# First attention in natural layout, shared expert with stationary weights

## The edit

In the first attention a step now holds the same 128 query columns of both batches. The query and key weights are block-diagonal, so that one set of three products makes the queries of both batches, and another the keys; the scores are six products a step, each on the 64 partitions of one batch. GpSimd multiplies the probabilities by the reciprocal of their row sum, two operations a step. After the transposes V is the stationary operand (64 columns) and the transposed probabilities the moving one (128 columns), and the output comes out in the layout of x, so that VectorE's normalisation of the output and the transposes back are gone. In the shared expert the gate and up weights are stationary and 512 tokens move; the activation comes out transposed already, two chunks are summed in PSUM by the down product, and the gathered rows are weighted and added by VectorE instead of ScalarE and GpSimd.

```diff
-        Qst = XNTh[:, 0:4].rearrange("p (u b) h t -> p u b (h t)", u=2)
-        Khi = XNTh[:, 4:8].rearrange("p (u b) h t -> p u b (h t)", u=2)
-        Klo = XNTl[:, 0:4].rearrange("p (u b) h t -> p u b (h t)", u=2)
+        QKh, QKl = [x[:, 0:4].rearrange("p (w u) h t -> p w u (h t)", w=2) for x in (XNTh, XNTl)]
...
+        def p_rows(n, b):
+
+            return PT[:, n % 2, 3, :] if b else Pb[:, n % 2, 0, :]
...
+            def normalise_a(base, p, n):
+
+                gp.wait_ge(a_rs, count(base, p, STEPS, n + 1))
+                gp.tensor_tensor(p_rows(n, 0), p_rows(n, 0), rsums[:, 2 * n:2 * n + 1].broadcast_to([P, D]),
+                                 op=ALU.mult).then_inc(a_norm, 1)
+                gp.tensor_tensor(p_rows(n, 1), p_rows(n, 1), rsums[:, 2 * n + 1:2 * n + 2].broadcast_to([P, D]),
+                                 op=ALU.mult).then_inc(a_norm, 1)
+
+            def pair_a(base, p):
+                for n in range(STEPS):
+                    normalise_a(base, p, n)
+                    if n == 1 and p + 2 < PAIRS:
+                        ctx_high(base, p + 2)
+                    if n == 1 and p == PAIRS - 1:
+                        make_rstd(1, 0)
+
...
-            for t in range(PAIRS):
-                gp.wait_ge(d_weighted, TOP_K * (t + 1))
-                gp.tensor_tensor(back_rows[0][:, t, :], back_rows[0][:, t, :], back_rows[1][:, t, :],
-                                 op=ALU.add).then_inc(d_both, 1)
...
+            def exponentials(base, p, n):
+                for b in range(2):
+                    act.wait_ge(a_max, count(base, p, 2 * STEPS, 2 * n + b + 1))
+                    if p or n >= 2:
+                        act.wait_ge(a_tr, count(base, p, 2 * STEPS, 2 * n + b - 3))
+                    s_bank = 2 * (n % 2) + b
+                    act.activation(p_rows(n, b), bank(s_bank), ACT.Exp, bias=neg_max[:, s_bank:s_bank + 1],
+                                   accum_out=sums[:, 2 * n + b:2 * n + b + 1]).then_inc(a_exp, 1)
...
+            def reciprocals(base, p, n):
+                dve.wait_ge(a_exp, count(base, p, 2 * STEPS, 2 * n + 2))
+                dve.reciprocal(rsums[:, 2 * n:2 * n + 2], sums[:, 2 * n:2 * n + 2]).then_inc(a_rs, 1)
+
+            def evacuate(base, p, n):
+                dve.wait_ge(a_tr, count(base, p, 2 * STEPS, 2 * n + 1))
+                if p or n >= 2:
+                    dve.wait_ge(a_pv, count(base, p, STEPS, n - 1))
+                dve.tensor_copy(PT[:, n % 2, 0, :], bank(4)).then_inc(a_ptD, 1)
...
+                    if n == 2 and p + 1 < PAIRS:
+                        normalised(base, p + 1)
+                    if n + 2 < STEPS:
+                        maxima(base, p, n + 2)
+                    elif p + 1 < PAIRS:
+                        maxima(base, p + 1, n + 2 - STEPS)
                     if p:
-                        if j == 1:
-                            outputs(base, p - 1)
-                        if j == 6:
+                        if n == 0:
                             residual(base, p - 1)
-                        if j == 7:
-                            m = numbers(base, p - 1)[0]
-                            statistics(m(0), a_x, m(1))
-                    if p + 1 < PAIRS:
...
+            def add_routed(t):
+                dve.wait_ge(returned[t], 16 * TOP_K)
+                dve.wait_ge(d_y, PAIRS + HALF_TILES)
+                for c in range(TOP_K):
+                    if c:
+                        dve.wait_ge(d_both, t + 1)
+                    last = dve.scalar_tensor_tensor(X[:, t, :], back_row(c, t), topw[:, t, c:c + 1], X[:, t, :], ALU.mult,
+                                                    ALU.add)
+                    last.then_inc((d_both, d_sum if t < HALF_TILES else d_routed)[c], 1)
+
+            def activated(k, q):
+                g = SHARED_UNITS * k + q
+                dve.wait_ge(d_th, g + 1)
+                dve.scalar_tensor_tensor(TH2, TH2, 1.0, bank((q + k) % 2), ALU.add, ALU.mult).then_inc(d_a1, 1)
+                dve.wait_ge(d_a1, g + 1)
+                dve.wait_ge(d_u, g + 1)
+                if q:
+                    dve.wait_ge(d_ah, g)
+                    dve.wait_ge(d_al, g)
+                dve.tensor_tensor(A22, bank(2 + (q + k) % 2), TH2, op=ALU.mult).then_inc(d_act, 1)
+
+            def act_low(k, q):
+                dve.wait_ge(d_ah, SHARED_UNITS * k + q + 1)
+                dve.tensor_tensor(Al2[:, (q + k) % 2, :], A22, Ah2[:, (q + k) % 2, :].bitcast(F32),
+                                  op=ALU.subtract).then_inc(d_al, 1)
+
+            def add_shared(k, t):
+                dve.wait_ge(d_acc, PAIRS * k + t + 1)
+                if k and t >= HALF_TILES:
+                    dve.wait_ge(d_routed, t - HALF_TILES + 1)
+                dve.scalar_tensor_tensor(X[:, t, :], bank(4 + t % HALF_TILES), 0.5, X[:, t, :], ALU.mult,
+                                         ALU.add).then_inc(d_sum if k and t >= HALF_TILES else d_y, 1)
+
...
-            def queries(base, p, b):
-                n, _, m = numbers(base, p)
-                if b:
-                    pe.wait_ge(a_q, m(1))
-                elif p:
-                    pe.wait_ge(a_v, n(0))
-                pe.wait_ge(a_cl, n(1))
-                three(bank(QV), wqk_h[:, 0, b, :], wqk_l[:, 0, b, :], CTXh[:, p % 2, :], CTXl[:, p % 2, :], True,
+            def queries(base, p):
+                if p:
+                    pe.wait_ge(a_v, count(base, p, 1, 0))
+                pe.wait_ge(a_cl, count(base, p, 1, 1))
+                three(bank(QKV), wqk_h[:, 0, :], wqk_l[:, 0, :], CTXh[:, p % 2, :], CTXl[:, p % 2, :], True,
                       True).then_inc(a_qps, 1)
 
-            def keys(base, p, b):
...
+            def scores_of(base, p, n):
+
+                u = p % 2
+                if n == 0:
+                    pe.wait_ge(a_q, count(base, p, 1, 1))
+                    pe.wait_ge(a_k, count(base, p, 1, 1))
+                if p or n >= 2:
+                    pe.wait_ge(a_exp, count(base, p, 2 * STEPS, 2 * n - 2))
+                at = slice(n * P, (n + 1) * P)
+                terms = ((QKh, QKh), (QKh, QKl), (QKl, QKh))
+                for k, (q, key) in enumerate(terms):
+                    for b in range(2):
+                        last = pe.matmul(bank(2 * (n % 2) + b), q[half[b], 0, u, at], key[half[b], 1, u, :],
+                                         start=(k == 0), stop=(k == 2))
+                last.then_inc(a_score, 1)
+
+            def turn(base, p, n):
+
+                if p or n:
+                    pe.wait_ge(a_ptD, count(base, p, STEPS, n))
+                    pe.wait_ge(a_ptA, count(base, p, STEPS, n))
+                for b in range(2):
+                    pe.wait_ge(a_norm, count(base, p, 2 * STEPS, 2 * n + b + 1))
+                    for sc in range(HC):
+                        last = pe.transpose(bank(4 + b)[:, sc * P:(sc + 1) * P], p_rows(n, b)[:, sc * P:(sc + 1) * P],
+                                            ident[:, :])
+                    last.then_inc(a_tr, 1)
+
...
+            def attend(base, p, n):
+
+                pe.wait_ge(a_ptD, count(base, p, STEPS, n + 1))
+                pe.wait_ge(a_ptA, count(base, p, STEPS, n + 1))
+                if n == 0:
+                    pe.wait_ge(a_v, count(base, p, 1, 1))
+                    if p:
+                        pe.wait_ge(a_x, count(base, p, 1, 0))
                 for sc in range(HC):
+                    for b in range(2):
+                        last = pe.matmul(bank(PV)[half[b], n * P:(n + 1) * P], Vs[:, p % 2, sc, half[b]],
+                                         PT[:, n % 2, b, sc * P:(sc + 1) * P], start=(sc == 0), stop=(sc == HC - 1))
                 last.then_inc(a_pv, 1)
...
-            def back(base, p):
-
-                pe.wait_ge(a_o, numbers(base, p)[0](1))
-                for tc in range(HC):
-                    last = pe.transpose(bank(4 + p % 2)[:, tc * P:(tc + 1) * P], Osb[:, p % 2, tc, :], ident[:, :])
-                last.then_inc(a_ot, 1)
...
+                more = p + 1 < PAIRS
+                turn(base, p, 0)
+                scores_of(base, p, 2)
+                if more:
+                    queries(base, p + 1)
+                if p:
+                    attend(base, p - 1, 3)
+                turn(base, p, 1)
+                scores_of(base, p, 3)
+                attend(base, p, 0)
+                if more:
+                    keys(base, p + 1)
+                turn(base, p, 2)
+                attend(base, p, 1)
+                if more:
+                    scores_of(base, p + 1, 0)
+                turn(base, p, 3)
+                if more:
+                    scores_of(base, p + 1, 1)
+                    values(base, p + 1)
+                attend(base, p, 2)
...
+            def gate_up(k, q):
+                v = (q + k) % 2
+                if k:
+                    pe.wait_ge(r_wlg, SLOT_TILES + q % 2 + 1)
                 else:
```

(205 more changed lines are left out.)

279 lines of the change are left out of this document (62 added, 217 removed).

## The program it belongs to

```python
x = x + _L0_xattn_ref(_layernorm(x), ctx, Wq, bq, Wk, bk, Wv, bv)   # 16 batches, attention over the 512 columns
x = x + _L0_ffn_ref(...)                                            # low-rank adapters
x = x + _L1_xattn_ref(...)                                          # grouped-query attention
x = x + _L1_ffn_ref(_layernorm(x), gate_w, w_gate_up, w_down, shared_w_gate_up, shared_w_down)

# _L0_xattn_ref, per batch b (c = 64 rows, t, s = 512 columns, d = 64)
q = einsum('dc,bct->btd', Wq, ctx) + bq
k = einsum('dc,bct->bdt', Wk, ctx) + bk[None, :, None]
attention = softmax(einsum('btd,bds->bts', q, k), axis=-1)
v = einsum('oc,bct->bto', Wv, x) + bv
out = einsum('bts,bsc->bct', attention, v)

# _L1_ffn_ref, 1024 tokens, 16 experts of width 128, top 2, and a shared expert of width 512
g_s, u_s = split(x2 @ shared_w_gate_up.T, 2)
shared_out = (silu(g_s) * u_s) @ shared_w_down.T
combine = top-2 of softmax(x2 @ gate_w.T), normalised
moe_out = sum over experts of combine * ((silu(g) * u) @ w_down)
out = moe_out + shared_out
```

## Where the time went without the edit

| what | us |
|---|---|
| median of 3 runs (lowest, highest) | 586.01 (583.41, 586.81) |
| the profiled execution: its time / its span | 582.32 / 580.5 |
| TensorE busy, 30 to 200 us of the span (first attention and adapters) | 163.25 of 170 |
| VectorE, ScalarE, GpSimd busy in the same stretch | 123.50, 97.24, 14.59 |
| TensorE busy, 260 to 380 us / 380 to 420 us / 420 to 460 us | 106.95 of 120 / 35.39 of 40 / 31.66 of 40 |
| TensorE busy, 460 to 540 us / 540 us to the end | 64.43 of 80 / 34.72 of 41 |
| TensorE's pause ahead of the first transpose of `shared(0)`, up to 383.03 us | 5.98 |
| first and last issue of the dispatch by GpSimd | 381.50, 400.77 |

### Profiler output for the unedited kernel

The page is one execution under the profiler, slowest core; times in us unless marked ns, Lnnn a source line. Parts: engine busy times, 40 slices in busy tenths (PEclk is TensorE's granted clock), DMA queues, the critical chain, the costliest instruction groups (busy, mean ns, idle before and its releaser), DMA issues.

```text
span 580.5 us, 11348 instructions
## 1 busy us (share of the span) xinstructions
PE 501.8 (86%) x3734; PEld 432.4 (75%) x3734; DVE 406.3 (70%) x857; ACT 279.1 (48%) x618; POOL 199.7 (34%) x171
## 2 busy tenths in 40 slices
PE   0699999999988689999999967959878888886996
PEld 0499999999976477888887747859766666665995
DVE  5567777777767646777787767565767777777467
ACT  0466655666653244334445324212356666665162
POOL 3200000000060163333213305255266666665783
PEclk9999999999999999999999996779999999999899
DMA  6910000000990000000000000045769999995543
GB/s 181 382 68 2 1 0 0 0 0 0 324 398 4 0 1 2 1 2 0 0 0 0 0 2 0 1 163 199 260 212 377 349 351 377 355 353 208 163 127 146
DMA packets 32333, 72.70 MB, mean 125 GB/s; under 512 B 5168, under 2 KB 5680, under 8 KB 31920
## 3 DMA queue, kind: packets, MB, share of 16 engines
q1 hardware_dynamic: 23984, 55.64, 26.9%
q0 software_dynamic: 2560, 8.39, 4.4%
q10 hardware_dynamic: 5760, 8.30, 3.9%
HBM read 49.51 MB, written 22.81 MB: 125 GB/s over the span
## 4 chain that ended last, share of the span: by engine, by line
PE 68%; DVE 14%; issue 9%; ACT 6%; DMA 1%; POOL 0%; DVEq 0%; SPq 0%; ACTq 0%; POOLq 0%
PE banks L1181 9%; PE banks L1236 9%; PE banks L1183 8%; PE banks L1182 8%; PE banks L1355 5%; PE banks L1225 5%; DVE Wh L1145 3%; ACT SXh L698 3%; PE banks L1390 3%; PE banks L1218 3%; PE banks L1219 3%; PE banks L1376 2%; PE banks L1532 2%; DVE Vs L1166 2%; DVE Vs L1162 2%
## 5 line engine op out<-in xcount | busy, mean ns | idle before, releaser
L1236 PEld LDWEIGHTS banks<-Vs,PT 128*128 128x128 f32 x512 | 66.8, 191 | 5.0
L538 ACT ACTIVATE Pb<-banks,neg_max 128x512 f32<-128x512 f32 x64 | 44.0, 688 | 52.3 <-DVE neg_max L819 52.2
L1236 PE MATMUL banks<-Vs,PT 128*128 128x64 f32 x512 | 64.0, 268 | 0.0
L819 DVE TENSOR_REDUCE neg_max<-banks 128x1 f32<-128x512 f32 x64 | 43.9, 686 | 23.0 <-PE banks L1219 23.0
L483 POOL TENSOR_TENSOR Wl<-Pb,Wh 128x1024 fp32r<-128x1024 f32 x17 | 40.6, 2385 | 33.1 <-ACT Wh L694 33.1
L483 POOL TENSOR_TENSOR Wl<-PT,Wh 128x1024 fp32r<-128x1024 f32 x16 | 38.7, 2416 | 20.5 <-ACT Wh L694 20.5
L624 ACT ACTIVATE PT<-banks 128x512 f32<-128x512 f32 x32 | 19.1, 596 | 55.2 <-PE banks L1376 55.2
L446 POOL TENSOR_TENSOR XNTh<-KTh,block_mask 128x512 fp32r<-128x512 f32 x16 | 16.7, 1043 | 76.7 <-DVE KTl L938 76.7
L1181 PE MATMUL banks<-Wh,XNTh 128*128 128x256 f32 x128 | 38.9, 304 | 2.2 <-DVE Wl L1147 1.1
L369 POOL TENSOR_SCALAR var_eps<-mean_var 128x4 f32<-128x4 f32 x8 | 2.0, 256 | 110.8 <-DVE mean_var L762 110.8
L1183 PE MATMUL banks<-Wh,XNTl 128*128 128x256 f32 x128 | 38.5, 301 | 0.0
(11 more groups left out here) (214 smaller groups left out, 1521.5 us busy)
## 6 DMA issues: line engine op xcount, KB each, us to landing
Pb<-in_w_all SPq DMA_DIRECT2D x17, 512.0 KB, 5.7
xs<-zeros SPq DMA_DIRECT2D x8, 1024.0 KB, 14.2
PT<-in_w_all SPq DMA_DIRECT2D x16, 512.0 KB, 6.1
ys<-CTX ACTq DMA_DIRECT2D x31, 256.0 KB, 5.4
Pb<-in_w_all SPq DMA_DIRECT2D x17, 256.0 KB, 4.5
Pb<-xs SPq DMA_DIRECT2D x16, 256.0 KB, 5.7
PT<-in_w_all SPq DMA_DIRECT2D x16, 256.0 KB, 5.4
PT<-xs SPq DMA_DIRECT2D x15, 256.0 KB, 6.2
```

The lines of the kernel that those rows point to most:

```text
L538: act.activation(Pb[:, j % 2, 0, :], bank(j % 2), ACT.Exp, bias=neg_max[:, j % 4:j % 4 + 1], accum_out=sums[:, p % 2, 2 * tc + b:2 * tc + ...
L819: dve.tensor_reduce(neg_max[:, j % 4:j % 4 + 1], bank(j % 2), AX.X, ALU.max, negate=True).then_inc(a_max, 1)
L1236: last = pe.matmul(bank(4 + u)[:, tc * P + 64 * b:tc * P + 64 * b + 64], PT[:, j % 2, 0, sc * P:(sc + 1) * P], Vs[:, u, sc, half[b]], star ...
```

## Measured

The kernel now needs 3.3% less time.

The changed kernel takes 566.03 us (median of 4 runs, 564.43 to 567.41) against 586.04 us (4 runs). The ratio is 0.9665, with a 95% interval of 0.9623 to 0.9708: 3.35% faster, and the medians differ by 20.0 us. The profiled execution took 566.99 us, with a span of 565.1 us. That of the kernel before took 582.32 us, 3.7 us less than its median, so the two spans differ by 15.4 us only; differences between the two traces are used here stage by stage, and not added up to the 20.0 us.

The account below looks back on a forecast made before the run. TensorE was taken to bound the first attention. From 586 us the terms took 26 (attention), 4 (shared expert) and 3 (end), about 553; for stalls the forecast was 556 us, range 540 to 573.

Parts of the forecast that it names:

- TensorE bounds the first attention: First attention: TensorE's rows follow without a pause, about 18.3 us a pair of batches; after the change it alone allows 12 to 18.5.
- Products on half the rows or columns overlap: First attention, a pair: scores +2.2 us in series or -1.1 if halves overlap; attend between 0 and -3.3 us.
- With imperfect overlap I take 15 us: First attention: a pair of batches takes 15 us, 3.3 saved a pair, 26 us in all.
- GpSimd was judged by its busy time: First attention: GpSimd's eight products near 1.04 us each stay off the limit unless both engines slow one another.
- Stationary weights save little in the gate and up products: Shared expert: twelve 256-column products take 1.41 us, 0.117 each, already half of a 512-column product, so little is saved.
- The expert tiles still wait for the dispatch, so 4 us come through: Shared expert: transposes, half the adds into X and most of a 5.98 us pause go, but only 4 us are saved.
- The end saves about 3 us: End of the kernel: the change saves about 3 us there.
- The slower way: First attention: evacuation, reciprocal, slowed GpSimd products, transposes and attend in series, 5.3 us a step; 602 us; slower: chance 0.07.

## Looking back

### Why the change saved 20 us, and where the prediction was off

The change makes the kernel faster mainly because TensorE, which worked through the first attention without a pause, has less to do there: a pair of batches takes 16.36 us instead of 18.31. With the new attention alone the kernel took 574.6 us against 587.8 on the same chip, 13.2 us saved; with the new shared expert alone 578.7 us, 9.1 us saved, mainly because the expert tiles begin sooner behind the dispatch of the rows. The prediction was 556 us, with a range of 540 to 573 us that holds the measured 566.0. Its direction and its bound were right, but its parts were not: 26 us were forecast for the attention and 7 for the rest. That the range held is its width, and some luck, as the shared expert gave more than forecast where the attention gave half.

**TensorE bounds the first attention: right.** With GpSimd's multiplications left out (the probabilities then stay unnormalised) TensorE's pauses fall from 1.37 to 0.06 us a pair, and a pair takes 14.7 us, the bare length of its list; the kernel took 555.9 us against 587.8 for the kernel before.

**Products on half the rows or columns overlap: right at the good end.** The prediction gave the scores +2.2 to -1.1 us a pair and attend 0 to -3.3. They came out at -0.7 and -2.5: two score products of 512 columns on 64 partitions each take the time of one, so that six take 0.91 us, and sixteen attend passes take 1.02 us where eight narrow ones took 0.81. The Trainium skill, "TensorEngine Tiling (Array Packing)", section "When to Use Tiling", names both cases, a contraction of 64 and a swap of operands where the streamed side has 64 columns; the trace agrees with 0.91 us for six products.

**"With imperfect overlap I take 15 us" a pair: the step that failed.** This term was to save 26 us, and the new attention alone saved 13.2. A pair takes 16.36 us, which over eight pairs is 10.9 us more than forecast, and the adapters behind the attention give back another 2.0. Three things were left out.
- TensorE's transposes were taken as unchanged. They went from 2.85 to 4.45 us a pair, and stayed at 4.03 with GpSimd's multiplications left out; one wait instead of two ahead of them left that at 4.03. Two things stand in the traces. Where the form of the products changes, from 64 weight columns or 64 partitions to 128x128 or back, fourteen times a pair, the first weight load of a block no longer runs ahead of its first product; before, all had one form and no weight load waited at all from 62 to 152 us. And eight transposes now stand in a row: the first four take 0.44 us even behind products of their own form, where four with a 512-column product behind them took 0.35. An estimate from these figures puts 4 x 0.09 = 0.36 us of the 1.18 us a pair down to the row, and the rest to the changes of form. The Trainium skill, "TensorEngine Tiling (Array Packing)", section "Key Properties", says that a change of tiling mode drains TensorE; the trace agrees with the gaps of 0.2 to 0.4 us ahead of such loads. No run took the changes of form away, so this cause is read, not shown.
- GpSimd was judged by its busy time, and that was right: its products kept to 1.05 to 1.09 us each. But they stand in series, and they begin late, because VectorE computes the reciprocal behind an evacuation that needs the transposes of the step before. Leaving the products out gained 12.2 us (555.9 against 568.1, the changed kernel scaled to the same chip); only moving the reciprocal ahead of the evacuation, with GpSimd's work as it was, gained 4.9 us (563.2). VectorE's maxima kept their 0.68 us beside the products, so the two engines did not slow one another there.
- The end of the attention handed on less than it saved. The adapters begin 15.6 us earlier, but from there to the first transposes of the next attention it takes 33.1 us instead of 31.1. The change puts two 3.5 us subtractions of GpSimd behind the last step of the attention, and VectorE's layer normalisation, 0.53 us elsewhere, takes 3.29 us beside them (VectorE's timeline, then GpSimd's, of the changed kernel):

```profile
158.20 3.29 DVE L764 TENSOR_SCALAR XN<-X,mean_var,rstd 128x512 f32 x1 [0.28 <-issue]
```

```profile
157.78 7.01 POOL L457 TENSOR_TENSOR Wl<-Pb,Wh 128x1536 fp32r<-128x1536 f32 x2
```

The Trainium skill, "SBUF — State Buffer", section "SBUF: two separate sides", says that VectorE and GpSimd share a pair of ports as an exclusive lock; the trace agrees, as the subtraction started first and the 3.29 us end 0.3 us after it. The next normalisation, 1.09 us, ends 0.3 us after the second subtraction. Moving the subtractions was not tried.

In the traces of the changed kernel and of the one before, the lead is 13.6 us when the next attention begins and 6.4 us at the first dispatch. Between the last query product of that attention and the first dispatch lie 65.2 us at a mean granted clock of 0.79, against 59.5 us at 0.85 in the profiled execution of the kernel before; with the new attention alone it is 64.0 us at 0.78. How much of this belongs to the change stays open.

**Stationary weights save little in the gate and up products: right.** Twenty-four products of 512 columns take 5.53 us (370.61 to 376.14), where four steps of twelve narrow ones took 4 x 1.41 = 5.64.

**"The expert tiles still wait for the dispatch, so 4 us come through": wrong.** In the kernel before they waited for TensorE, not for the dispatch: the dispatch's last issue was at 400.77 us, but the first expert tile began at 418.53, when TensorE's last shared product was done and added. Without the transposes, with work in place of the pause of 5.98 us, and with a shorter run-out, the first tile now begins 27.7 us after the first dispatch instead of 37.0, 9.3 us sooner; the new shared expert alone saved 9.1 us. There it does meet the dispatch: TensorE is idle for 3.58 us. It waits for an addition of VectorE that stands behind the conversion of a tile's weights, and those are loaded behind the dispatched rows (issued at 398.13 and converted from 400.91). Both times of the kernel before stood in its trace.

**"The end saves about 3 us": 1.7 came.** From the last tile's last transpose to the end of the span it takes 46.2 us instead of 47.9. VectorE's list sets that end: with the last activation moved ahead of ten additions, TensorE's pause of 5.56 us went and its last product came 8.5 us sooner, and the kernel still took 0.9659 of the time before, against 0.9665.

**The slower way**, a series of evacuation, reciprocal, products and transposes at 5.3 us a step, did not come: the series is there, but it costs TensorE 1.37 us of pauses a pair.

### What to carry to other kernels

Judge an engine that is put between two steps by when it can start, not by its busy share: GpSimd was busy for 66 of 120 us of the attention (30 to 150 us) and still cost 12 us, and 5 of them went with one reordering of another engine's list. Where a change mixes products on part of the array with full ones, look at the changes of form and at what stands in a row as well as at the columns: here four transposes went from 0.35 to 0.44 us and more. And before a stage is said to wait for a transfer, compare the transfer's last issue with the start of the stage: a gap of 18 us, as here, says that something else holds it.

### What the runs showed of the hardware

- Forms of products: while all had 128x128 weights, no weight load waited from 62 to 152 us; with forms mixed, loads wait for 4.5 us ahead of the attend passes in the 81 us from 58 to 139 (the list of waits of the weight loads of the changed kernel):

```profile
PEld banks L1283 <- issue: 4.5, 15, 0.4
```

- TensorE's clock after a pause: behind the 5.56 us without work the granted clock was 0.50 from 555.6 to 560 us, the 1.2 GHz level, and products of 512 columns issued every 0.43 us instead of 0.23. It cost nothing here: with that pause taken away the kernel took the same time, as VectorE set the end.
- VectorE beside GpSimd: an operation from SBUF to SBUF went from 0.53 to 3.29 us beside a subtraction of GpSimd, while maxima that read PSUM kept their 0.68 us beside its products.
